# V products two groups behind the scores in a fused attention and FFN kernel, with shared units in the sliding layer

**Trace summary.** The page is one execution under the profiler, slowest core; times in us unless marked ns, Lnnn a source line. Parts: engine busy times, 40 slices in busy tenths (PEclk is TensorE's granted clock), DMA queues, the critical chain, the costliest instruction groups (busy, mean ns, idle before and its releaser), DMA issues.

```text
span 2838.5 us, 32938 instructions; the slowest of 8 cores (2806.9 to 2838.5 us)
## 1 busy us (share of the span) xinstructions
PE 2679.6 (94%) x10226; PEld 1170.7 (41%) x10226; DVE 1751.0 (62%) x2127; ACT 886.5 (31%) x1079; POOL 82.5 (3%) x125
## 2 busy tenths in 40 slices
PE   4999999999999999999898999999899899999997
PEld 1444444433544343335444333345444344444443
DVE  2564564475456558845766788843836687666664
ACT  1241231263134135521432365511613231321310
POOL 0010000000000000000000000000000000000001
PEclk9999998899999999999999999999999999999999
DMA  4415526322551642246526422242224123415224
GB/s 139 141 55 176 169 56 211 117 66 82 169 171 38 222 123 67 66 118 192 158 69 209 138 75 66 88 151 95 75 80 158 68 89 119 144 66 169 67 90 156
DMA packets 96761, 333.91 MB, mean 118 GB/s; under 512 B 14416, under 2 KB 27472, under 8 KB 83792
## 3 DMA queue, kind: packets, MB, share of 16 engines
q1 hardware_dynamic: 83904, 289.46, 32.5%
q0 software_dynamic: 11536, 41.95, 4.4%
q10 hardware_dynamic: 1152, 0.40, 0.1%
HBM read 273.03 MB, written 37.75 MB: 109 GB/s over the span
## 4 chain that ended last, share of the span: by engine, by line
PE 74%; DVE 10%; issue 5%; DVEq 4%; ACT 3%; DMA 3%; SPq 1%; ACTq 0%; POOL 0%; POOLq 0%
PE ps L510 17%; PE ps L589 14%; PE ps L975 13%; PE ps L573 9%; PE ps L553 9%; PE ps L997 5%; PE ps L531 2%; PE ps L580 2%; DVE prod L1119 2%; DVE acc_t L701 1%; ACT P L810 1%; PE ps L541 1%; DVE P L686 1%; DVE acc_t L708 1%; DVEq L1121 1%
## 5 line engine op out<-in xcount | busy, mean ns | idle before, releaser
L510 PE MATMUL ps<-X,wring 128*128 128x512 f32 x1280 | 574.7, 608 | 18.5 <-ACT X L771 18.5
L810 ACT ACTIVATE P<-ps,consts 128x1024 f32<-128x1024 f32 (+3 forms) x496 | 416.2, 878 | 222.9 <-PE ps L553 91.3
L589 PE MATMUL ps<-QA,wring 128*128 128x512 f32 x1024 | 462.8, 615 | 0.0
L975 PE MATMUL ps<-z,gu 128*128 128x512 f16 x2048 | 449.6, 382 | 10.7 <-DVE gt L1108 5.6
L573 PE MATMUL ps<-P,V 128*64 128x512 f32 (+3 forms) x1984 | 381.8, 496 | 43.1 <-DVE P L686 42.4
L553 PE MATMUL ps<-QA,K 64*128 64x512 f32 (+3 forms) x1984 | 380.9, 502 | 8.3 <-ACT P L810 6.9
L510 PEld LDWEIGHTS ps<-X,wring 128*128 128x128 f32 x1280 | 247.6, 195 | 338.5 <-issue 338.3
L589 PEld LDWEIGHTS ps<-QA,wring 128*128 128x128 f32 x1024 | 201.4, 198 | 265.3 <-issue 265.3
L975 PEld LDWEIGHTS ps<-z,gu 128*128 128x128 fp8e4 x2048 | 201.4, 98 | 258.9 <-issue 23.4
L553 PEld LDWEIGHTS ps<-QA,K 64*128 64x128 f32 x1984 | 167.7, 187 | 239.2 <-issue 228.7
L708 DVE TENSOR_TENSOR acc_t<-acc_t,P 128x1024 f32<-128x1024 f32 (+1 forms) x240 | 254.7, 1061 | 11.3 <-DVE acc_t L708 0.5
(11 more groups left out here) (128 smaller groups left out, 1904.3 us busy)
## 6 DMA issues: line engine op xcount, KB each, us to landing
wring<-wsl SPq DMA_DIRECT2D x80, 1024.0 KB, 7.7
wf<-wgu SPq DMA_DIRECT2D x128, 512.0 KB, 5.0
wf<-wdn SPq DMA_DIRECT2D x64, 512.0 KB, 4.6
gu<-qgu SPq DMA_DIRECT2D x64, 512.0 KB, 3.2
QA<-rot SPq DMA_DIRECT2D x256, 64.0 KB, 2.0
dnw<-qdn SPq DMA_DIRECT2D x16, 1024.0 KB, 5.1
X<-xL SPq DMA_DIRECT2D x16, 512.0 KB, 11.1
xn_scr<-X POOLq DMA_DIRECT2D x16, 512.0 KB, 3.3
```

Source lines behind the costliest of these rows:

```text
L510: mm = e.matmul(bank(k, u, b), ws[:, kc * 256 + b * 128:kc * 256 + b * 128 + 128], wx[:, kc * TW:(kc + 1) * TW], start=kc == 0, stop=kc == ...
L589: mm = e.matmul(bank(k, u, b), ws[:, kc * 256 + b * 128:kc * 256 + b * 128 + 128], k.QA[:, kc * TW:(kc + 1) * TW], start=kc == 0, stop=kc ...
L810: e.activation(halves(po, i.qoff, i.N), halves(slot(k, u), i.qoff, i.N), AF.Exp, bias=c_[:, 0:1], scale=0.125).then_inc(m["free%d" % (u % ...
L975: mm = e.matmul(bank(k, u, b), k.gu[:, o:o + 128], z[:, kc * TW:(kc + 1) * TW], start=kc == 0, stop=kc == NC - 1)
```

**Timings so far.**

| | us |
|---|---|
| time, median of 3 runs | 2823.9 |
| profiled execution, its time | 2840.01 |
| its span (slowest core) | 2838.5 |
| busy: TensorE / VectorE / ScalarE | 2679.6 / 1751.0 / 886.5 |
| 0 to 60 us: TensorE busy | 23.07 |
| 1970 to 2060 us (last sliding attention): TensorE / VectorE / ScalarE busy | 79.96 / 69.88 / 46.24 |
| mean granted TensorE clock of this core | 0.971 |

**Reference program.**

```python
xn = _layernorm(x, axis=-1)
s = xn + global_latent_attn(rmsnorm(xn, norm1_w), ...)      # causal
s = s + local_gqa_attn(rmsnorm(s, norm2_w), ...)            # 0 <= i - j < 256
# both: q, k = qk_norm(rope(..)); softmax(q k / 8) v, then wo
g = _silu(ffn(xn))                                          # bitlinear gate, up, down
x = x + s * g
```

**Modification.** A group's V products come two groups behind its scores, and P has six buffers instead of four (`RING`). In the sliding layer of tiles 1 to 3 the chunks are joined in units: chunks -1 and 2 share one, chunks -2 and 3 another, so that a pair has four units instead of six; each unit has one exponential, one sum and one mask operation, also where it has two masked blocks. The matmuls of a chunk stay as they were. The tables `mean`, `norm1_w` and `norm2_w` are loaded first, under a semaphore of their own, on which TensorE starts; the others are waited for where they are first used. In the statistics of the second rms, VectorE adds the two halves of the sums of squares, and TensorE makes half as many matmuls. The tiles `var`, `r` and `stg` now share memory with other tiles.

```diff
+        "masks": np.concatenate([kk > qq, kk <= qq, kk > qq], axis=1),
...
-            out.append((k0, qoff, TW - qoff, [(qoff, "d")] if k0 >= t0 else []))
+            out.append(([(k0, qoff, TW - qoff)], [(qoff // 128, "d")] if k0 >= t0 else []))
     else:
+        blocks = {}
         for j in range(-2, 4):
-            k0 = t0 + j * 128
-            if k0 < 0:
-                continue
-            lo = max(0, j) * 128
-            hi = min(4, j + 3) * 128
-            subs = []
-            if j >= 0:
-                subs.append((j * 128, "d"))
+            lo, hi = max(0, j), min(4, j + 3)
+            subs = [(j, "d")] if j >= 0 else []
             if j + 2 <= 3:
-                subs.append(((j + 2) * 128, "u"))
-            out.append((k0, lo, hi - lo, subs))
+                subs.append((j + 2, "u"))
+            blocks[j] = ((t0 + j * 128, lo * 128, (hi - lo) * 128), subs)
+        for js in ((0,), (1,), (2,), (3,)) if t == 0 else ((-1, 2), (0,), (1,), (-2, 3)):
+            out.append(([blocks[j][0] for j in js], [s for j in js for s in blocks[j][1]]))
...
-        self.k0, self.qoff, self.N, self.subs = chunk
+        self.parts, self.subs = chunk
+        self.lo, self.hi = self.parts[0][1] // 128, (self.parts[-1][1] + self.parts[-1][2]) // 128
+        self.step = 1 if sum(x[2] for x in self.parts) == 128 * (self.hi - self.lo) else self.hi - self.lo - 1
...
+RING = 6
+def order_of(layer, t):
+    return 2, 2
...
-        for i in range(0, len(u) + 2, 2):
-            for x in u[i:i + 2]:
+        size, lag = order_of(layer, t)
+        groups = [u[a:a + size] for a in range(0, len(u), size)]
+        for i in range(len(groups) + lag):
+            sums = list(groups[i - 1]) if 0 < i <= len(groups) else []
+            for x in groups[i] if i < len(groups) else []:
                 yield "S", n, x, next(use)
-                if i:
-                    yield "ac", n, UNIT_ROW[x.i - 2], None
-            if i == len(u):
-                for x in u[-2:]:
-                    yield "ac", n, x, None
-            if i:
-                for x in u[i - 2:i]:
-                    yield "PV", n, x, None
-                if i > 2:
-                    for x in u[i - 4:i - 2]:
-                        if x.ends:
-                            yield "den", n, x, next(use)
-            if i in (2, 4):
-                yield "ss", n, 2 + i // 2, None
-            if 4 < i < len(u):
-                yield from weigh((i - 4) * among // (len(u) - 6) - (i - 6) * among // (len(u) - 6))
-        for x in u[-2:]:
-            if x.ends:
-                yield "den", n, x, next(use)
+                if sums:
+                    yield "ac", n, sums.pop(0), None
+            for x in sums:
+                yield "ac", n, x, None
+            if i == 2:
+                yield "ss", n, 4, None
+            for x in groups[i - lag] if i >= lag else []:
+                yield "PV", n, x, None
+            if i == 1:
+                yield "ss", n, 3, None
+            for x in groups[i - 2] if i > 1 else []:
+                if x.ends:
+                    yield "den", n, x, next(use)
...
+def queries(ap, x):
+    return ap.rearrange("p (h b n) -> p h b n", h=2, b=4)[:, :, x.lo:x.hi:x.step, :]
+def masked(ap, x):
+    b0, b1 = x.subs[0][0], x.subs[-1][0]
+    return ap.rearrange("p (h b n) -> p h b n", h=2, b=4)[:, :, b0:b1 + 1:max(1, b1 - b0), :]
+def masks(k, x):
+    o = 0 if x.subs[0][1] == "u" else 128
+    n = len(x.subs)
+    return k.tb["masks"][:, o:o + 128 * n].rearrange("p (b n) -> p b n", b=n).unsqueeze(1).broadcast_to([128, 2, n, 128])
...
-        for h in range(2):
-            e.matmul(bank(k, u, 0), tb["mean"][:, :], k.rot[0][:, h * TW:(h + 1) * TW],
-                     start=h == 0, stop=h == 1)
+        e.matmul(bank(k, u, 0), tb["mean"][:, :], k.rot[0][:, 0:TW], start=True, stop=True)
         for a in range(4):
-            for h in range(2):
-                o = h * TW + a * 128
-                mm = e.matmul(bank(k, u, 1)[:, a:a + 1], k.rot[0][:, o:o + 128], tb["mean"][:, 0:1],
-                              start=a == 0 and h == 0, stop=h == 1, skip_group_check=True)
+            mm = e.matmul(bank(k, u, 1)[:, a:a + 1], k.rot[0][:, a * 128:a * 128 + 128], tb["mean"][:, 0:1],
+                          start=a == 0, stop=True, skip_group_check=True)
...
+        for k0, q0, N in i.parts:
+            for h in range(2):
+                if layer == 0:
+                    kt = k.K0[64 * h:64 * h + 64, (i.p % 2) * S + k0:(i.p % 2) * S + k0 + 128]
+                else:
+                    o = (i.p % 2) * 1024 + k0 % 1024
+                    kt = k.K1[64 * h:64 * h + 64, o:o + 128]
+                q = k.QA[64 * h:64 * h + 64, i.p * TW + q0:i.p * TW + q0 + N]
+                mm = e.matmul(bank(k, u, h)[:, q0:q0 + N], kt, q, start=True, stop=True)
...
+        for x, (k0, q0, N) in enumerate(i.parts):
+            for h in range(2):
+                c = (k0 // 128) * 256 if layer == 0 else ((k0 % 1024) // 128) * 256
+                o = c + 128 * (i.p % 2) + 64 * h
+                v = (k.V0 if layer == 0 else k.V1)[:, o:o + 64]
+                mm = e.matmul(acc_bank(k, i.p % 2)[64 * h:64 * h + 64, q0:q0 + N], v,
+                              p_of(k, i)[:, h * TW + q0:h * TW + q0 + N], start=i.opens and x == 0, stop=i.ends,
+                              skip_group_check=True)
...
-        for so, kind in i.subs:
-            v = halves(po, so, 128)
-            op = e.tensor_tensor(v, v, twice(tb["mask_diag" if kind == "d" else "mask_su"][:, :]), ALU.mult)
         if i.subs:
-            op.then_inc(m["mk"], 1)
+            v = masked(po, i)
+            e.tensor_tensor(v, v, masks(k, i), ALU.mult).then_inc(m["mk"], 1)
...
+            v = queries(acc, i)
+            e.tensor_tensor(v, v, queries(p_of(k, i), i), ALU.add).then_inc(m["acc"], 1)
...
-                e.tensor_tensor(k.rot[0][:, :], k.rot[0][:, :], k.sq[:, :], ALU.add
-                                ).then_inc(m["xss"], 1)
+                op = e.tensor_tensor(k.rot[0][:, :], k.rot[0][:, :], k.sq[:, :], ALU.add)
+                if i < 3:
+                    op.then_inc(m["xss"], 1)
+                else:
+                    e.drain()
+                    e.tensor_tensor(k.rot[0][:, 0:TW], k.rot[0][:, 0:TW], k.rot[0][:, TW:2 * TW], ALU.add
+                                    ).then_inc(m["xss"], 1)
...
-        if i.i >= 4:
-            e.wait_ge(m["pv"], i.i - 3)
-            e.wait_ge(m["acc"], UNIT_ROW[i.i - 4].nacc)
-        po = k.P[:, (i.i % 4) * 1024:(i.i % 4) * 1024 + 1024]
-        e.activation(halves(po, i.qoff, i.N), halves(slot(k, u), i.qoff, i.N), AF.Exp,
+        if i.i >= RING:
+            e.wait_ge(m["pv"], i.i - RING + 1)
+            e.wait_ge(m["acc"], UNIT_ROW[i.i - RING].nacc)
+        if n and layer == 0 and i.opens and i.p == 0:
+            e.wait_ge(m["sst"], 64 * t)
+        e.activation(queries(p_of(k, i), i), queries(slot(k, u), i), AF.Exp,
...
+FIRST_TABLES = ("mean", "norm1_w", "norm2_w")
...
-    e.wait_ge(k.sem["tabs"], 128)
+    e.wait_ge(k.sem["tab0"], 48)
...
+    for name in FIRST_TABLES:
+        e.dma_start(out=k.tb[name][:, :], in_=k.tab[name][:, :]).then_inc(k.sem["tab0"], 16)
     for name in k.tab:
-        e.dma_start(out=k.tb[name][:, :], in_=k.tab[name][:, :]).then_inc(k.sem["tabs"], 16)
+        if name not in FIRST_TABLES:
+            e.dma_start(out=k.tb[name][:, :], in_=k.tab[name][:, :]).then_inc(k.sem["tabs"], 16)
```

More of the change, by code:

```diff
@@ L71, in host_tables @@
         "rope": np.stack([_rope_tables(1e6), _rope_tables(1e4)], axis=1).reshape(NT, 2, 128, 2 * TW),
-        "mask_diag": (kk <= qq),
-        "mask_su": (kk > qq),
+        "masks": np.concatenate([kk > qq, kk <= qq, kk > qq], axis=1),
         "ones": np.ones((128, 128)),
@@ L136, in unit_table @@
             for ci, c in enumerate(ch):
-                nm += 1 if c[3] else 0
+                nm += 1 if c[1] else 0
                 na += 0 if ci == 1 and not zeroed(8 * n) else 1
@@ L204, in events @@
         u = UNITS[n]
-        for i in range(0, len(u) + 2, 2):
-            for x in u[i:i + 2]:
-                yield "S", n, x, next(use)
-                if i:
-                    yield "ac", n, UNIT_ROW[x.i - 2], None
-            if i == len(u):
-                for x in u[-2:]:
-                    yield "ac", n, x, None
-            if i:
-                for x in u[i - 2:i]:
-                    yield "PV", n, x, None
-                if i > 2:
-                    for x in u[i - 4:i - 2]:
-                        if x.ends:
-                            yield "den", n, x, next(use)
-            if i in (2, 4):
-                yield "ss", n, 2 + i // 2, None
-            if 4 < i < len(u):
-                yield from weigh((i - 4) * among // (len(u) - 6) - (i - 6) * among // (len(u) - 6))
-        for x in u[-2:]:
-            if x.ends:
-                yield "den", n, x, next(use)
+        size, lag = order_of(layer, t)
```

(48 more changed lines are left out.)

**Predicted.** The prediction took TensorE to bound the attention part, busy for 2679.6 of 2838.5 us. Its savings, 12 + 45 + 7 + 6 = 70 us, gave 2754 us, with a range of 2722 to 2794 us.

**Effect.** The edit saved 3.0% of the run time.

The changed kernel takes 2745.8 us (median) where the kernel before takes 2823.9: a ratio of 0.9702, with a 95% interval of 0.9644 to 0.9760.

The account below looks back on a forecast made before the run.

Parts of the forecast that it names:

- 45 of TensorE's waits in attention: In attention, TensorE's waits at V products and denominators were to shrink, 35 us of the first and 10 of the second.
- The start: At the kernel's start, mean and norm tables issued first let the first matmuls start at about 12 us, saving 12 us.
- The V products' waits: In attention, V products wait 42.4 us for VectorE's masks; one more group between scores and products saves 35 us.
- The denominators' waits: In attention, denominators wait 21.8 us for the sums; with their order kept, these shrink only in part, by 10 us.
- VectorE's relief: In the sliding layer, units sharing a mask, exponential and sum shorten VectorE's work, busy 69.88 of 90 us.
- The second rms: In the second rms, half the matmuls go, saving about 7 us; the extra VectorE add falls under the K projection.
- A higher clock after fewer stops: Fewer TensorE stops leave the clock higher for a while after each: 6 us, an estimate only.
- The way to a slower kernel: Sliding layer: wide VectorE operations make TensorE wait 1.5 us more per 32 pairs, 2860 us; slower by over 1%: chance 0.02.

**Why the prediction was right, point by point.**

The forecast was 2754 us, as the sum of four savings: 12 us at the start, 45 of TensorE's waits in attention, 7 in the second rms and 6 by the clock. Measured were 2745.8 us. An attention stage is here the time from the first score matmul of a layer to its first matmul of wo; there are eight. A unit is the work on one chunk of 128 keys for two heads, or on two chunks where they are joined; a group is two units. **The main cause of the outcome is the V products' greater distance from the scores, together with the six buffers that it needs: put back to one group behind, the attention stages are 29.5 us longer (18.7 in the global layer, 10.8 in the sliding one). Next come the joined units of the sliding layer: with six units per pair instead of four its stages are 20.9 us longer.** With both undone it is 53.0 us of the 56.3 that the attention stages gained. With four buffers instead of six, the stages with the greater distance are 64.4 us longer, which is 34.9 us longer than one group behind with six.

- *The start, 12 us from loading the mean and norm tables first.* Right. The first matmul went from 26.5 to 12.2 us, and the first projection from 45.3 to 31.4 us, 13.9 us earlier (medians of the cores). From there to the first scores it takes 83.2 us in both kernels, so the gain was kept. The matmuls of the first input chunks now run while the rest lands.

- *The V products' waits, 35 of 42.4 us.* The mechanism was right: TensorE's waits at the V products for the masks went from 42.4 to 1.1 us, and to 30.9 with the distance alone taken back. But the forecast took TensorE's idle time for all that its stops cost, and they cost more. Here is one of these waits in the kernel before (TensorE's timeline, core 6, last sliding stage):

```profile
1993.00 0.65 PE L573 MATMUL ps<-P,V 128*64 128x256 f32 x4
1993.97 0.44 PE L573 MATMUL ps<-P,V 128*64 128x128 f32 x4 [0.32 <-DVE P L686]
```

  The row says 0.32 us of idle time. In the changed kernel, four such matmuls of 256 columns, two heads at once, take 0.48 us right behind scores when the next V product follows at once (0.27 and 0.22 us from one pass to the next, medians); here the start of the next is 0.97 us away, so the stop cost about 0.49. The rest is booked as busy, since a matmul's modelled end lies behind the time at which the next could have started. Here are the sums of the table by stretch over the eight attention stages (core 6 of before, then of after):

```profile
sum 889.00, PE 815.29 PEld 311.72 DVE 724.45 ACT 514.15 POOL 32.34; mean PE 101.91 PEld 38.97 DVE 90.56 ACT 64.27 POOL 4.04
```

```profile
sum 833.40, PE 785.92 PEld 314.14 DVE 710.99 ACT 498.44 POOL 32.34; mean PE 98.24 PEld 39.27 DVE 88.87 ACT 62.31 POOL 4.04
```

  The stages lost 55.6 us, 29.4 of them in TensorE's "busy" time, for the same scores, V products and denominators. This is why 56 us came out of rows that held 64 us of waits before and still 37 after. Measured from start to start over these matmuls of core 6, the stops that the rows list at 73 us (those of the scores included) cost about 86, and the 45 us listed after the change about 50. So some 8 of the 29.4 us are parts of stops; another 8 are changes between kinds of matmul (last section), of which the joined units save 48, and some 5 are delays too short for a row. The rest I have not isolated. The Trainium skill says in "Perfetto Trace Analysis", in its opening note, that matmul busy time is a bad metric for how close a kernel is to its roofline, because matmuls are pipelined; by these rows the trace agrees.

- *The denominators' waits, 10 of 21.8 us less.* Wrong in sign: TensorE's waits at the denominators for the sums grew to 35.9 us. The order of denominator and sum stayed, as the forecast said, but TensorE no longer stops at the V products and reaches the denominator sooner. With the distance alone taken back they were 24.2 us. A part of the first wait was moved, not removed.

- *A part that the forecast did not price: the joined units save TensorE's time too.* It counted them only as VectorE's relief. With the distance in place and six units per pair again, the V products waited only 2.8 us for masks, and yet a pair of heads took 7.60 us instead of 6.75. Two changes fewer between scores and the other matmuls give about 0.35 us of that (last section), and a wait for a bank in the group of narrow chunks about 0.32. The remaining 0.2 us is in matmuls right behind that wait and around the denominators, each of which starts 0.02 to 0.08 us later; why stays open.

- *The second rms, 7 us.* Right: the sliding projections went from 88.7 to 86.9 us, four times 1.8 us.

- *A higher clock after fewer stops, 6 us.* Not found in the attention stages. The granted clock did rise there: on core 6, one less the granted clock, times the length of each stage, makes 21 us before and 10 after. But where matmuls without a listed wait start about twice as far apart as usual, as they would at 1.2 GHz in place of 2.4, this adds only 6 to 7 us on a core before, and 5 to 10 us after. What the clock gave in the other stages is open; no run shows the 6 us.

- *The way to a slower kernel: one new wait per pair of heads, moved there by the wide operations and the ring.* It did not come with six buffers. (The forecast priced it for 32 pairs; joined units are in 24 of them.) With four buffers something like it did come: exponentials waited 206.7 us for V products.

That the total came within 8 us of the forecast was in part luck: the denominators (10 us forecast, 14 us lost by their rows) and the clock went one way, and the uncounted joined units and the hidden parts of the stops the other.

**What to carry to other kernels.**

To put a consumer further behind its producer can need more buffers to pay. Here, with V products two groups behind, four buffers made the attention stages longer than in the kernel before (896.4 against 888.3 us), although the units were joined; with six they were shorter by 3.4% than one group behind with six (29.5 of 861.5 us). Five were not tried. In a stream of pipelined matmuls, measure a stop from start to start of its neighbours, not by the idle time of the row. When narrow pieces of work share an engine that changes between kinds of matmul, join them: the number of bursts, and how long each is against the release of its banks, costs time even where no wait of any size is listed.

**What was not expected of the hardware.**

A change of the kind of matmul costs about 0.1 us before the first matmul of the new kind, and 0.05 to 0.1 us more behind it. In the traces of both kernels, from the second pass of a 512-column score matmul to the next score it is 0.422 us, and to the next V product 0.519 (medians); with 128 columns 0.105 and 0.202. The first step within the new kind is longer too: between two passes of 512 columns it is 0.480 us for V products and 0.533 for scores, where later steps take 0.429. So a change and the way back cost about 0.35 us together. Score matmuls use 64 rows and 128 columns of the array, V products 128 rows and 64 columns; between V products and denominators, which use the same part, the step is 0.429 us, with no such cost. The Trainium skill says in "TensorEngine Tiling (Array Packing)", under "Key Properties", that changing the tiling mode drains TensorE; the trace agrees that such a change costs time, and gives the price ahead of the first V product, about 97 ns at either width.

In some executions pairs of neighbouring cores run projections, in which TensorE hardly waits, at a granted clock of 0.81, between the two levels of 1.2 and 2.4 GHz. Here is the table by stretch of the kernel with six units, cores 4 to 7 over the same time (the stretch, the busy time of TensorE, its weight loads, VectorE, ScalarE and GpSimd, then the granted clock, the DMA share and GB/s):

```profile
440.00:470.00 30.00, 30.00 (x59) 12.75 (x58) 20.15 (x20) 6.92 (x10) 1.60 (x3) 0.81 0.57 190
440.00:470.00 30.00, 30.00 (x58) 12.67 (x57) 18.46 (x18) 5.58 (x8) 1.06 (x2) 0.81 0.61 199
440.00:470.00 30.00, 30.00 (x79) 14.82 (x78) 9.94 (x11) 3.51 (x4) 0.00 (x0) 1.00 0.61 205
440.00:470.00 30.00, 28.54 (x73) 13.49 (x72) 11.21 (x12) 3.42 (x4) 0.83 (x2) 1.00 0.71 228
```

Cores 4 and 5 end at 2811.2 and 2814.8 us there, cores 6 and 7 at 2754.7 and 2760.4, some 55 us apart. The clock of 0.81 lay on cores 4 and 5 from 176 to 335 us and from 404 to 563, over two output products and the projections behind them, which are together some 52 us longer than on cores 6 and 7. On core 5 the granted clock was 1.00 from 150 to 172 us, in the attention stage, then 0.91 from 172 to 180 and 0.81 from 180 to 190, with TensorE busy throughout from 172 on. The Trainium skill names in "TensorE: Matmul & The Clock Gate", section "Seeing it yourself", a third state of 81.2% under a peak-current limit that takes a whole die; the level agrees, but here two cores of a die had it and the other two did not, and what sets it off no run here shows.
